# A new unit order for every engine of a three-layer decoder kernel on one core

### What is the reference?

```python
def attn(x, wq, wk, wv, wo):                       # 16 heads
    sim  = einsum('bnkh,bmhk->bnhm', q, k) / sqrt(16)
    attn = softmax(sim, axis=1)                    # over the queries n
    o    = einsum('bnhm,bmhv->bnhv', attn, v)
    return einsum('bnhv,dhv->bnd', o, wo)
def xattn(ctx, x, fm_w, fm_b, fc_w, fc_b):         # keys and values: the context
    v, k, q = (concat(exp(z), exp(-z)) for z in (fm_w @ t + fm_b for t in (ctx, ctx, x)))
    return softmax(q @ k / 16) @ v @ fc_w.T + fc_b
def ffn(x, W_r, W_k, W_v, mu_r, mu_k):
    xr, xk = (mu * x + (1 - mu) * x_prev for mu in (mu_r, mu_k))
    return sigmoid(xr @ W_r) * (square(relu(xk @ W_k)) @ W_v)
x = x + attn(layernorm(x));  x = x + xattn(ctx, layernorm(x));  x = x + ffn(layernorm(x))
```

### What does the change do?

Both tables hold new places for all five engines; the functions that do the work stay as they are, and so do the units. Among the units that move on TensorE, four go from before the last `weigh` to behind it (now place 352): `t3` of the third batch's second half, `fr` and `fv` of its first half, and `kv` of the last batch. VectorE's `mix` of the third batch's second half and its part of `kv` move likewise. In the new order TensorE goes 191 times from one tile form to another. The core of the diff, with the lines of one unit brought together, and of `ATTENTION` quads 34 to 50 and the last two:

```diff
UNITS = [
...
-    ("t3", 2, (1,), dict(pe=352, act=432)),
+    ("t3", 2, (1,), dict(pe=357, act=432)),
-    ("fr", 2, (0,), dict(pe=345, act=427)),
+    ("fr", 2, (0,), dict(pe=358, act=433)),
-    ("kv", 3, (), dict(pe=337, dve=370)),
+    ("kv", 3, (), dict(pe=362, dve=399)),
-    ("fv", 2, (0,), dict(pe=354, dve=391, sp=57)),
+    ("fv", 2, (0,), dict(pe=370, dve=411, sp=57)),
-    ("fv", 2, (1,), dict(pe=382, dve=423, sp=58)),
+    ("fv", 2, (1,), dict(pe=389, dve=430, sp=58)),
-    ("fk", 2, (1,), dict(pe=369, act=445, pool=128)),
+    ("fk", 2, (1,), dict(pe=375, act=452, pool=129)),
-    ("fr", 2, (1,), dict(pe=370, act=444)),
+    ("fr", 2, (1,), dict(pe=378, act=451)),
-    ("mix", 2, (1,), dict(dve=392, pool=121)),
+    ("mix", 2, (1,), dict(dve=396, pool=123)),
-    ("fc", 3, (1,), dict(pe=389, dve=428)),
+    ("fc", 3, (1,), dict(pe=388, dve=426)),
-    ("fk", 3, (0,), dict(pe=391, act=463)),
+    ("fk", 3, (0,), dict(pe=390, act=463)),
-    ("ln2", 3, (1,), dict(dve=398, do=400, pool=123)),
+    ("ln2", 3, (1,), dict(dve=395, do=398, pool=121)),
-    ("t2", 3, (0,), dict(pe=361, act=434, dve=399)),
+    ("t2", 3, (0,), dict(pe=360, act=434, dve=397)),
-    ("warm", 0, (14, 1), dict(pe=362)),
+    ("warm", 0, (14, 1), dict(pe=364)),
-    ("warm", 0, (16, 1), dict(pe=364)),
+    ("warm", 0, (16, 1), dict(pe=369)),
-    ("warm", 0, (15, 1), dict(pe=374)),
+    ("warm", 0, (15, 1), dict(pe=382)),
-    ("warm", 0, (6, 1), dict(pe=377)),
+    ("warm", 0, (6, 1), dict(pe=361)),
-    ("warm", 0, (12, 1), dict(pe=384)),
+    ("warm", 0, (12, 1), dict(pe=397)),
-    ("warm", 0, (7, 1), dict(pe=390)),
+    ("warm", 0, (7, 1), dict(pe=396)),
-    ("warm", 0, (11, 1), dict(pe=397)),
+    ("warm", 0, (11, 1), dict(pe=359)),
-    ("xs", 1, (1,), dict(pe=196)),
+    ("xs", 1, (1,), dict(pe=199)),
     ("xs", 1, (2,), dict(pe=210)),
-    ("xs", 1, (3,), dict(pe=224)),
+    ("xs", 1, (3,), dict(pe=225)),
-    ("z", 1, (1,), dict(pe=206)),
+    ("z", 1, (1,), dict(pe=202)),
-    ("pv", 1, (0,), dict(pe=220)),
+    ("pv", 1, (0,), dict(pe=219)),
     ("pv", 1, (1,), dict(pe=238)),
...
]

ATTENTION = [
...
-    dict(scores=(182, 185), weigh=197, max=(200, 203), exp=(222, 224, 225, 226), rsum=208, scale=59),
-    dict(scores=(187, 190), weigh=198, max=(206, 209), exp=(228, 230, 232, 233), rsum=214, scale=61, ot_hi=243, ot_lo=223),
-    dict(scores=(192, 195), weigh=208, max=(213, 215), exp=(237, 238, 239, 240), rsum=224, scale=63),
-    dict(scores=(199, 200), weigh=212, max=(219, 220), exp=(245, 246, 249, 250), rsum=227, scale=64, ot_hi=259, ot_lo=239),
-    dict(scores=(205, 207), weigh=222, max=(226, 228), exp=(254, 255, 256, 258), rsum=237, scale=69),
-    dict(scores=(211, 213), weigh=223, max=(232, 234), exp=(260, 262, 263, 266), rsum=238, scale=70, ot_hi=275, ot_lo=247),
-    dict(scores=(218, 221), weigh=227, max=(236, 242), exp=(268, 270, 273, 274), rsum=246, scale=71),
-    dict(scores=(225, 226), weigh=237, max=(251, 252), exp=(280, 281, 282, 283), rsum=256, scale=77, ot_hi=294, ot_lo=270),
-    dict(scores=(233, 234), weigh=248, max=(258, 260), exp=(286, 288, 291, 292), rsum=265, scale=80),
-    dict(scores=(241, 242), weigh=253, max=(267, 268), exp=(295, 296, 297, 298), rsum=276, scale=81, ot_hi=310, ot_lo=285),
-    dict(scores=(246, 247), weigh=262, max=(273, 275), exp=(300, 302, 303, 304), rsum=280, scale=84),
-    dict(scores=(251, 252), weigh=263, max=(279, 281), exp=(306, 307, 308, 309), rsum=287, scale=86, ot_hi=321, ot_lo=291),
-    dict(scores=(255, 256), weigh=268, max=(283, 284), exp=(312, 313, 314, 316), rsum=292, scale=87),
-    dict(scores=(260, 261), weigh=269, max=(288, 289), exp=(317, 319, 320, 322), rsum=293, scale=88, ot_hi=328, ot_lo=299),
-    dict(scores=(266, 267), weigh=284, max=(294, 295), exp=(323, 324, 325, 326), rsum=303, scale=90),
-    dict(scores=(270, 271), weigh=286, max=(298, 300), exp=(329, 330, 331, 332), rsum=306, scale=92, ot_hi=347, ot_lo=316),
-    dict(scores=(275, 276), weigh=292, max=(304, 307), exp=(335, 336, 337, 339), rsum=318, scale=94),
...
-    dict(scores=(347, 348), weigh=355, max=(384, 385), exp=(422, 423, 424, 425), rsum=388, scale=119),
-    dict(scores=(351, 353), weigh=356, max=(386, 387), exp=(428, 429, 430, 431), rsum=390, scale=120, ot_hi=433, ot_lo=393),
...
+    dict(scores=(180, 184), weigh=200, max=(198, 203), exp=(221, 223, 224, 225), rsum=215, scale=60),
+    dict(scores=(186, 189), weigh=201, max=(205, 207), exp=(228, 229, 230, 233), rsum=217, scale=62, ot_hi=247, ot_lo=226),
+    dict(scores=(191, 197), weigh=211, max=(210, 216), exp=(236, 237, 240, 241), rsum=222, scale=64),
+    dict(scores=(198, 203), weigh=212, max=(219, 224), exp=(242, 244, 250, 251), rsum=227, scale=66, ot_hi=261, ot_lo=239),
+    dict(scores=(204, 209), weigh=222, max=(225, 229), exp=(254, 255, 257, 258), rsum=233, scale=69),
+    dict(scores=(213, 214), weigh=223, max=(234, 235), exp=(263, 264, 266, 267), rsum=238, scale=70, ot_hi=277, ot_lo=252),
+    dict(scores=(220, 221), weigh=231, max=(241, 242), exp=(270, 272, 273, 274), rsum=248, scale=74),
+    dict(scores=(224, 226), weigh=237, max=(246, 254), exp=(275, 276, 281, 282), rsum=257, scale=77, ot_hi=296, ot_lo=269),
+    dict(scores=(232, 236), weigh=248, max=(258, 260), exp=(287, 288, 289, 290), rsum=270, scale=80),
+    dict(scores=(239, 240), weigh=249, max=(263, 266), exp=(293, 295, 297, 299), rsum=272, scale=81, ot_hi=305, ot_lo=279),
+    dict(scores=(246, 247), weigh=259, max=(273, 274), exp=(301, 302, 303, 304), rsum=280, scale=82),
+    dict(scores=(250, 251), weigh=260, max=(277, 278), exp=(306, 307, 309, 310), rsum=284, scale=83, ot_hi=317, ot_lo=291),
+    dict(scores=(256, 257), weigh=268, max=(285, 286), exp=(311, 312, 313, 316), rsum=292, scale=85),
+    dict(scores=(261, 262), weigh=269, max=(289, 290), exp=(318, 319, 320, 321), rsum=293, scale=86, ot_hi=328, ot_lo=299),
+    dict(scores=(266, 267), weigh=283, max=(294, 295), exp=(324, 325, 326, 327), rsum=300, scale=89),
+    dict(scores=(270, 271), weigh=286, max=(298, 301), exp=(329, 330, 331, 332), rsum=306, scale=91, ot_hi=346, ot_lo=318),
+    dict(scores=(275, 276), weigh=293, max=(304, 307), exp=(336, 337, 339, 340), rsum=312, scale=94),
...
+    dict(scores=(343, 345), weigh=351, max=(379, 381), exp=(420, 422, 423, 424), rsum=385, scale=116),
+    dict(scores=(347, 349), weigh=352, max=(384, 386), exp=(425, 426, 429, 430), rsum=388, scale=117, ot_hi=431, ot_lo=389),
]
```

More of the change, by code:

```diff
@@ L57 @@
-    ("kf", 0, (1,), dict(pe=47, act=57)),
-    ("kv", 0, (), dict(pe=72, dve=81)),
-    ("ld", 0, (1,), dict(sp=4)),
+    ("cut", 0, ("v0",), dict(act=6, dve=9)),
+    ("cut", 0, ("v1",), dict(act=7, pool=2)),
+    ("fc", 0, (0,), dict(pe=133, dve=149)),
+    ("fc", 0, (1,), dict(pe=153, dve=176)),
+    ("fc", 1, (0,), dict(pe=227, dve=250)),
+    ("fc", 1, (1,), dict(pe=243, dve=271)),
+    ("fc", 2, (0,), dict(pe=325, dve=363)),
+    ("fc", 2, (1,), dict(pe=344, dve=380)),
+    ("fc", 3, (0,), dict(pe=381, dve=420)),
@@ new lines @@
+    ("fc", 3, (1,), dict(pe=388, dve=426)),
+    ("feat", 0, (), dict(act=21, dve=21)),
+    ("first", 0, (0,), dict(pe=9, act=8, dve=10)),
+    ("first", 0, (1,), dict(pe=10, act=9, dve=12)),
+    ("fk", 0, (0,), dict(pe=163, act=198, pool=51)),
+    ("fk", 0, (1,), dict(pe=192, act=231, pool=65)),
+    ("fk", 1, (0,), dict(pe=265, act=322, pool=87)),
+    ("fk", 1, (1,), dict(pe=289, act=353, pool=95)),
+    ("fk", 2, (0,), dict(pe=346, act=427, pool=122)),
+    ("fk", 2, (1,), dict(pe=375, act=452, pool=129)),
@@ L68 @@
[L68 to L90, removed]
@@ new lines @@
+    ("ld", 2, (5,), dict(sp=38)),
+    ("ld", 2, (6,), dict(sp=41)),
+    ("ld", 2, (7,), dict(sp=43)),
+    ("ld", 3, (0,), dict(sp=46)),
+    ("ld", 3, (1,), dict(sp=47)),
+    ("ld", 3, (2,), dict(sp=48)),
+    ("ld", 3, (3,), dict(sp=49)),
+    ("ld", 3, (4,), dict(sp=51)),
+    ("ld", 3, (5,), dict(sp=53)),
+    ("ld", 3, (6,), dict(sp=54)),
+    ("ld", 3, (7,), dict(sp=56)),
+    ("ln1", 0, (0,), dict(dve=0, do=2, pool=0)),
+    ("ln1", 0, (1,), dict(dve=1, do=3, pool=1)),
+    ("ln1", 1, (0,), dict(dve=26, pool=6)),
@@ new lines @@
+    ("ln1", 1, (1,), dict(dve=34, pool=9)),
+    ("ln1", 2, (0,), dict(dve=39, pool=13)),
+    ("ln1", 2, (1,), dict(dve=56, pool=41)),
+    ("ln1", 3, (0,), dict(dve=253, pool=75)),
+    ("ln1", 3, (1,), dict(dve=262, pool=79)),
+    ("ln2", 0, (0,), dict(dve=97, pool=24)),
+    ("ln2", 0, (1,), dict(dve=106, pool=28)),
+    ("ln2", 1, (0,), dict(dve=196, pool=56)),
+    ("ln2", 1, (1,), dict(dve=206, pool=59)),
+    ("ln2", 2, (0,), dict(dve=303, pool=90)),
+    ("ln2", 2, (1,), dict(dve=311, pool=92)),
@@ new lines @@
+    ("ln2", 3, (0,), dict(dve=392, do=394, pool=120)),
+    ("ln2", 3, (1,), dict(dve=395, do=398, pool=121)),
+    ("ln3", 0, (0,), dict(dve=154, pool=43)),
+    ("ln3", 0, (1,), dict(dve=185, pool=53)),
+    ("ln3", 1, (0,), dict(dve=261, pool=78)),
+    ("ln3", 1, (1,), dict(dve=276, pool=88)),
```

(239 more changed lines are left out.)

453 lines of the change are left out of this document (101 added, 352 removed).

### What does the profiler show before the change?

The page is one execution under the profiler, slowest core; times in us unless marked ns, Lnnn a source line. Parts: engine busy times, 40 slices in busy tenths (PEclk is TensorE's granted clock), DMA queues, the critical chain, the costliest instruction groups (busy, mean ns, idle before and its releaser), DMA issues.

```text
span 437.1 us, 8223 instructions
## 1 busy us (share of the span) xinstructions
PE 423.9 (97%) x2732; PEld 272.7 (62%) x2732; DVE 367.5 (84%) x668; ACT 303.0 (69%) x766; POOL 154.4 (35%) x199
## 2 busy tenths in 40 slices
PE   8999999999999999999999999999999999989897
PEld 6755463566456766566655875566566765467776
DVE  5798777989999887688989898689998989768875
ACT  3868987776796673767788576765788675717642
POOL 2263211118241732208252535107631252453510
PEclk9999999999999999999999999999999999999999
DMA  8679004508200005533203001841101200000001
GB/s 286 226 247 328 18 0 147 191 0 276 85 29 1 1 12 183 190 118 105 71 26 120 2 2 49 288 166 55 46 1 49 73 1 1 1 24 2 1 26 48
DMA packets 22593, 38.23 MB, mean 87 GB/s; under 512 B 2840, under 2 KB 7704, under 8 KB 22296
## 3 DMA queue, kind: packets, MB, share of 16 engines
q1 hardware_dynamic: 22552, 37.71, 25.7%
HBM read 23.02 MB, written 14.68 MB: 86 GB/s over the span
## 4 chain that ended last, share of the span: by engine, by line
PE 75%; DVE 9%; ACT 7%; issue 7%; POOL 1%; DMA 1%; ACTq 0%; DVEq 0%; POOLq 0%
PE av_bank L929 24%; PE s_pair L915 8%; PE m_bank L860 7%; PE m_bank L864 6%; DVE nmax L1460 3%; PE m_bank L1082 3%; ACT e_sb L1222 3%; PE m_bank L1172 3%; PE m_bank L1147 2%; PE m_bank L1094 2%; PE m_bank L989 2%; PE m_bank L1007 2%; PE m_bank L949 2%; PE m_bank L1111 1%; PE m_bank L964 1%
## 5 line engine op out<-in xcount | busy, mean ns | idle before, releaser
L1222 ACT ACTIVATE e_sb<-s_pair,nmax 128x512 f32<-128x512 f32 x256 | 173.9, 690 | 63.8 <-DVE nmax L1460 63.6
L1460 DVE TENSOR_REDUCE nmax<-s_pair 128x2 f32<-128x1024 f32 x128 | 153.2, 1214 | 22.4 <-PE s_pair L915 21.8
L929 PE MATMUL av_bank<-e_sb,v_sb 128*64 128x512 f32 x512 | 119.4, 601 | 1.3 <-DVE ot_lo L1472 0.7
L1765 POOL TENSOR_TENSOR v_sb<-v_sb,rsum 128x256 f32<-128x256 f32 x64 | 40.1, 629 | 153.7 <-DVE rsum L1468 153.6
L929 PEld LDWEIGHTS av_bank<-e_sb,v_sb 128*64 128x64 f32 x512 | 33.1, 136 | 61.3 <-issue 54.9
L915 PE MATMUL s_pair<-q_st,k_st 64*128 64x512 f32 x256 | 53.6, 464 | 1.1 <-ACT e_sb L1222 1.0
L1222 ACT ACTIVATION_READ_ACCUMULATOR e_sb<-s_pair,nmax 128x1 f32 x256 | 52.8, 206 | 0.0
L915 PEld LDWEIGHTS s_pair<-q_st,k_st 64*128 64x128 f32 x256 | 22.0, 184 | 36.9 <-ACT e_sb L1222 19.6
L860 PE MATMUL m_bank<-wo_hi,ot_hi 128*128 128x256 f32 x128 | 36.4, 290 | 0.0
L1774 POOL TENSOR_TENSOR rstd<-veps,power 128x2 f32<-128x2 f32 x24 | 17.1, 712 | 51.9 <-DVE veps L1528 51.9
L864 PE MATMUL m_bank<-wo_lo,ot_hi 128*128 128x256 f32 x128 | 34.9, 278 | 0.0
(11 more groups left out here) (202 smaller groups left out, 812.8 us busy)
## 6 DMA issues: line engine op xcount, KB each, us to landing
q_st<-q_parts SPq DMA_DIRECT2D x31, 256.0 KB, 3.7
k_st<-k_parts SPq DMA_DIRECT2D x31, 256.0 KB, 3.6
k_parts<-qkt_hi SPq DMA_DIRECT2D x7, 512.0 KB, 3.1
k_parts<-qkt_lo SPq DMA_DIRECT2D x7, 512.0 KB, 4.1
q_parts<-qkt_hi SPq DMA_DIRECT2D x8, 256.0 KB, 2.0
q_parts<-qkt_lo SPq DMA_DIRECT2D x8, 256.0 KB, 2.5
out<-x_sb SPq DMA_DIRECT2D x7, 256.0 KB, 2.2
x_sb<-in_x SPq DMA_DIRECT2D x3, 512.0 KB, 5.8
```

The source lines that it names most:

```text
L929: mm = pe.matmul(av_bank[n % AV_BANKS][64 * par:64 * par + 64, :], v_sb[:, m, 2 * p + par, :], e_sb[:, (4 * q + 2 * i + par) % E_RING, :], ...
L1222: act.activation(e_sb[:, g % E_RING, :], s_pair[k // 2][:, k % 2, :], ACT.Exp, bias=nmax[:, g % 8:g % 8 + 1], accum_out=esum[:, q % 4, k:k ...
L1460: dve.tensor_reduce(nmax[:, at:at + 2], s_pair[i][:, :, :], AX_X, ALU.max, negate=True)\
L1765: pool.tensor_tensor(v_sb[:, m:m + 2, 2 * p:2 * p + 2, :], v_sb[:, m:m + 2, 2 * p:2 * p + 2, :], rsum[:, q % 4, :].rearrange("p (m h) -> p ...
```

### How fast was the old version?

| | before |
|---|---|
| measured time, median of 3 | 438.95 us (438.94 to 439.33) |
| span of the profiled execution | 437.1 us |
| TensorE busy | 423.9 us (97%) |
| VectorE / ScalarE / GpSimd busy | 367.5 / 303.0 / 154.4 us |
| granted TensorE clock | 1.00 throughout |
| last value product ends | 383.9 us |
| chain that ended last, by engine | PE 75%, DVE 9%, ACT 7%, issue 7% |

### Did it help?

New time over old: 1.004, so close to no change.

The changed kernel takes 441.25 us (median of 22 runs, 437.77 to 443.89) where the old one takes 439.38 us (22 runs): 1.004 times, 95% interval 1.0027 to 1.0053. It is slower by about 1.9 us; 434.5 us had been forecast, some 4.5 us less than the 438.95 us of the old kernel's first three runs.

The account below looks back on a forecast made before the run. TensorE was taken to bound 60 to 360 us, a VectorE and ScalarE chain the tail after the last value product. Sum: -5.2 - 3.8 + 3 + 1.3 = -4.7 us from 438.95, about 434.3; predicted 434.5 us, range 430.5 to 438.6.

Parts of the forecast that it names:

- Step 1: TensorE-bound part before the last value product: four units moved behind it take 5.2 us out of that part.
- Step 2: TensorE, whole kernel: perhaps 20 fewer tile form changes of some 210, at 0.19 us each, save 3.8 us.
- Step 3: Tail: last batch's key/value unit costs VectorE 2.0 us for its first part; with third batch's second mix, 3 us charged.
- The value product at the very end: End of the tail: a 1.73 us value product replaces a warming pair of 0.43 us, costing 1.3 us.
- The opposing case: Tail: VectorE and ScalarE work lands on the chain (7 us), TensorE waits, little of 3.8 us real: 441 us; slower 0.18.

### Why was the prediction wrong?

**The main cause.** Most of the forecast gain, 3.8 us for fewer changes of tile form on TensorE, was not there: at most 0.4 us of it shows. What was left to gain is about 1 us, and the new order loses more than that, because it makes TensorE wait about 2 us in two places where the old one kept it at work, and because behind such a wait TensorE often runs for 3.4 us at half clock (a spell). In the profile the waits are 2.2 us at the start, for a load that stands too late in the sync engine's queue, and 2.1 us in the tail, for the key block of the cross-attention. The old kernel has neither wait and showed no spell in 44 runs; the changed one has 1.3 a run. In six of the eight changed kernels the runs with one spell more are longer by 1.3 to 2.4 us (439.29 and 440.55 us with the load early and the last batch's key/value unit back ahead of the last value product, 439.58 and 441.63 us with the wait in the tail filled with products that nobody reads); in the two others, of 4 and 6 runs, by 0.9 us or in no clear order. With both waits removed, by the early load and the key/value unit back, the kernel took 439.53 us, like the old one (1.0006 times, 0.9994 to 1.0017), with 0.3 spells a run. With the load early and the wait in the tail only filled with useless products, it took 439.96 us, with 0.25 spells, against 441.17 us and 1.3 spells unfilled. That last comparison separates the clock from the wait, since the key block came just as late; its intervals overlap a little (1.0003 to 1.0032, and 1.0016 to 1.0056), but the times within it, split by spells, say the same.

The Trainium skill's page "TensorE: Matmul & The Clock Gate" (Part 1, What's actually happening) puts it so: "the default state is throttled, and activity releases the throttle." The traces agree in this much: TensorE's granted clock had only the levels 1.00 and 0.50, in six profiled kernels it fell to 0.50 at the end of a wait, or of two close together, of 1.7 to 3.2 us in all, or up to 0.4 us behind it, and it rose again after 3.4 us in which TensorE was at work (3.31 us or more of each). Not every such wait brought the fall: of eight single waits of 1.75 us or more in the nine profiles, five did.

**Step 1, that four units behind the last value product relieve the part that TensorE bounds: right, and of about the size forecast.** The forecast took 5.2 us off that part and gave back 4.3 us in the tail, 0.9 us in all. With the load early, so that no spell falls there, TensorE's work ahead of the end of the last value product went from 378.31 us to 372.72 us, 5.6 us less. The tail did not take the work into its idle time, which stayed at 7.6 to 7.8 us: its work grew by 4.7 us and its length by 4.9 us, which leaves 0.3 us of the 5.2 us. The idle time of the tail is made of waits on VectorE, ScalarE and GpSimd; new work either stood at other times than these gaps or made gaps of its own. Between two kernels that both have the load early the gain is larger: with all four units back ahead of the last value product the kernel was 1.25 us slower (441.17 to 442.42 us). The units differ: putting only the key/value unit back made it 1.6 us faster, and putting the other three back as well 2.9 us slower.

**Step 2, that fewer changes of tile form save 3.8 us: mis-sized, by the count.** The forecast counted one stretch (34 changes instead of 39) and spread it over the whole, to some 210 before. The whole old table has 198, the new one 191, and ahead of the last value product 185 and 178: in the first eight quads of attention (four score tiles each) the new order has ten changes more (34 against 24). The price holds: in the old kernel's trace all nine groups of eight full-size FFN products that follow another form end 1.92 us behind the product before them, all eleven that follow their own form 1.73 us. At 0.19 us a change, seven are worth 1.3 us; of the 5.6 us saved ahead of the last value product, the moved units are 5.2 us, so 0.4 us of it at most can be theirs. Over the whole span nothing shows: without a spell, with the load early and the key/value unit back, TensorE's work is 374.24 + 49.77 = 424.01 us, against 423.94 us in the old kernel.

**Step 3, that the key/value unit costs VectorE 2.0 us in the tail, and 3 us with the mix: the right place, the wrong size and the wrong consequence.** The four instructions of its first part took 3.11 us there; where GpSimd was idle they took 1.17 us. Most of the delay is in two of them, of 1.29 and 1.03 us: each ended 0.15 us behind a GpSimd TENSOR_TENSOR that was at work when it began, the bias addition of the last batch and the squaring in the third batch's FFN; the third batch's mix came only after these two. The forecast read it as time on VectorE's chain. It was a wait of TensorE, which can cost the clock as well; the unit as a whole cost 1.6 us (441.17 against 439.53 us, with the load early). The value product at the very end cost what was charged: 1.73 us in a stretch without gaps, for a pair of 0.43 us.

**Step 4, which is missing: the start.** The forecast had no term for the first 60 us. The new table also reordered the sync engine, and one load went out 5 us later; in the profile TensorE waited 2.2 us for it and lost 1.4 us more at half clock (5.09 instead of 3.65 us for sixteen products). In the old order this one move alone took the kernel from 439.49 us to 443.72 us.

**The opposing case** named 441 us, by work on the tail's chain and waits for maxima and exponentials. The time came out by luck, for the waits were others: a load and the key block.

**What stays open.** In the new order neither repair alone moved the median by more than its interval: 441.17 us with the load early, 441.01 us with the key/value unit back. The wait at the start varies: with the late load it was 2.2 us in the changed kernel, 2.9 us in the old order with that load moved, and 0.6 us with the key/value unit alone back. There is a third place that no experiment repaired: about 280 us the new order makes TensorE wait for exponentials in every profile, 0.9 to 1.8 us, where the old kernel does not wait. In one of them a spell followed (1.75 us), and another stood at the start behind two waits of 0.8 us; which wait brings one changes from run to run, and only one run of each kernel left a trace. With the key/value unit alone back the spells fell to 0.45 a run and the time by only 0.2 us; that is not explained by spells alone. With the load early and all four units back the kernel is 2.9 us slower than the old one, and its two runs without a spell are 2.5 us slower; which part of the reordering costs this is open. The one run of the changed kernel without a spell took 437.77 us, less than any of the old kernel's; that is no ground for saying that the order would be faster at full clock.

### What carries over to other kernels?

Where TensorE bounds a kernel, taking work from its full stretch into a tail with idle time gains much only if the work fits the gaps as they lie; compare the tail's idle time before and after, not its share. Look in a new order for single waits of TensorE longer than any of the old one, since each can cost its own length and some 1.4 us by half clock behind it, and filling such a wait with products that nobody reads can be worth more than they cost. A count that carries a term of the sum is made over the whole table, and a reordering touches every queue, the transfers included.

### What did the runs show of the hardware?

The same four VectorE instructions (key block, 32 partitions x 256, float32) took 1.17 us with GpSimd idle, 2.00 us with GpSimd at work for part of the time, and 3.11 us with GpSimd at work almost throughout. The Trainium skill's "GPSIMD Engine Reference" (1. Specifications) lists GpSimd's SBUF interfaces as shared with VectorE; the three durations agree. One such instruction alone took 0.27 to 0.29 us. In ten cases in the traces a GpSimd TENSOR_TENSOR was at work when it began; it then took 1.03 to 1.30 us and ended 0.14 to 0.15 us behind that one. Beside GpSimd's shorter TENSOR_SCALARs alone it took 0.27 to 0.48 us.

A wait of TensorE does not always bring the spell: in the old order with the late load, one run waited 2.9 us at full clock throughout, and three others of the same kernel showed a spell. In six of the eight changed kernels the runs fall into groups 1.3 to 2.4 us apart, and a median of few runs can miss by as much.
